# First chunk by pairs of batches, queries' weights on their own, first stores between the loads

### What is the reference?

```python
x = x + attn(layernorm(x), ...)      # 16 heads, two softmaxes of head size 8 each, o = a1 - lam * a2
x = x + xattn(layernorm(x), ctx, ctx, ...)
x = x + ffn(layernorm(x), ...)       # shared expert, and 2 of 16 routed experts

# attn begins with
qkv = (x @ W_qkv).reshape(B, N, 3, H, 2 * hd)
q, k, v = qkv[:, :, 0], qkv[:, :, 1], qkv[:, :, 2]
scores = einsum('bhqd,bhkd->bhqk', qh, kh) * scale    # for each of the two halves of a head
```

### Which lines change?

The first chunk of x is loaded, measured, scaled and normalised in two pairs of batches, each with its own waits. The queries' half of the weights is loaded ahead of the keys' half; ScalarE rearranges the first product's weights, then copies the turned x, then rearranges the other three. The identity transposes are 22 and three times 3 in place of 36 and three times 4. On the sync queue the first half's stores of first, second and third parts stand between the loads of the small weights and biases, and the six fetches of the first unit's queries stand together ahead of the second half's store of third parts. The semaphores of the returned rows are merged with those of x.

```diff
 KQ = len(PAIRS) * HD
 KM = KQ + 3
 FS = SH // P
-WARM = 36
+WARM, RUNG = 22, 3
 
 AHEAD = 2
 SCATTERS = 4
...
         G = Own(nc.gpsimd, sem("gpsimd_order"))
 
         x_in = [sem(f"x_in{c}") for c in range(NC)]
+        x_pair_in, pair_normal = sem("x_pair_in"), sem("pair_normal")
         ctx_in = [sem(f"ctx_in{c}") for c in range(NC)]
         ctx1_in = sem("ctx1_in")
-        Wqk_loaded, Wv_loaded = sem("Wqk_loaded"), sem("Wv_loaded")
+        Wqk_loaded, Wv_loaded = [sem(f"Wqk_loaded{i}") for i in range(2)], sem("Wv_loaded")
         lam_in, weights_in, biases_in, head_weights_in = (
             sem(n) for n in ("lam_in", "weights_in", "biases_in", "head_weights_in"))
         shared_in, router_in, routed_in = sem("shared_in"), sem("router_in"), sem("routed_in")
...
         xt_put, r_raised, r_acted, r_gated, r_copied, r_lowered, y_put = (
             sem(n) for n in ("xt_put", "r_raised", "r_acted", "r_gated", "r_copied", "r_lowered",
                              "y_put"))
-        rows_back = [sem(f"rows_back{c}") for c in range(NC)]
         rows_known, spare_made = sem("rows_known"), sem("spare_made")
         routed_added, out_stored = sem("routed_added"), sem("out_stored")
 
...
             t.wait_ge(ident_made, 1)
             for _ in range(WARM):
                 t.transpose(ps[:, 0, 0:P], ident[:, :], ident[:, :])
-            for ready in (norm.stated, norm.eps_added, norm.scaled):
-                t.wait_ge(ready, 1)
-                for _ in range(4):
+            for done in range(3):
+                t.wait_ge(pair_normal, done + 1)
+                for _ in range(RUNG):
                     t.transpose(ps[:, 0, 0:P], ident[:, :], ident[:, :])
             turn(norm, 0, 4, xn)
             for i in range(4):
...
                     v.tensor_scalar(tile[:, j, 0:D], X[:, c * CB + j, :], N.mv[:, j, 0:1], N.y[:, j:j + 1],
                                     ALU.subtract, ALU.mult).then_inc(N.normed, 1)
 
+            def stats_of_pair(i):
+                for j in (2 * i, 2 * i + 1):
+                    r = v.bn_stats(norm.st[:, j, :], X[:, j, :])
+                V.mark(r)
+                V.settle()
+                for j in (2 * i, 2 * i + 1):
+                    r = v.bn_aggr(norm.mv[:, j, :], norm.st[:, j, :])
+                r.then_inc((pair_normal, norm.stated)[i], 1)
+
+            def normalize_pair(i):
+                v.wait_ge((pair_normal, norm.scaled)[i], (3, 1)[i])
+                for j in (2 * i, 2 * i + 1):
+                    v.tensor_scalar(xn[:, j, 0:D], X[:, j, :], norm.mv[:, j, 0:1], norm.y[:, j:j + 1],
+                                    ALU.subtract, ALU.mult).then_inc(norm.normed, 1)
+
             def step(ins):
                 V.mark(ins)
                 V.settle()
...
             v.tensor_copy(identb[:, :], ident[:, :]).then_inc(identb_made, 1)
             v.memset(mpart[:, :, :], 0.0).then_inc(mpart_cleared, 1)
             v.memset(ones_of(1), TWO_ONES).then_inc(k_ones[1], 1)
-            v.wait_ge(x_in[0], 16)
-            stats(norm, 0, 0)
-            normalize(norm, 0, 0, xn)
+            for i in range(2):
+                v.wait_ge((x_pair_in, x_in[0])[i], 16)
+                stats_of_pair(i)
+            for i in range(2):
+                normalize_pair(i)
             v.wait_ge(x_in[1], 16)
             stats(norm, 1, 1)
             split(0, 0)
...
                 gate_up(NC - 1, f)
                 for _ in range(ROUTED_WITH_UP[f]):
                     if b % CB == 0:
-                        v.wait_ge(rows_back[b // CB], 16)
+                        v.wait_ge(x_in[b // CB], 32)
                     if b == 0:
                         v.wait_ge(shared_added, CB * (NC - 1))
                     add_routed(b)
...
             for j in range(CB):
                 if b < NB:
                     if b % CB == 0:
-                        v.wait_ge(rows_back[b // CB], 16)
+                        v.wait_ge(x_in[b // CB], 32)
                     add_routed(b)
                     b += 1
                 v.wait_ge(routed_added, 2 * ((NC - 1) * CB + j + 1))
...
             a.wait_ge(ident_made, 1)
             fill(ones_of(0), TWO_ONES, k_ones[0])
             fill(Vp[:, :, :, :, VD:VP].rearrange("p c b h d -> p (c b h) d"), 1.0, v_ones)
-            a.wait_ge(Wqk_loaded, 16)
-            for f in ORDER:
+            for i, f in enumerate(ORDER):
+                if i < 2:
+                    a.wait_ge(Wqk_loaded[f // 2], 16)
+                if i == 1:
+                    put_turned(norm, 0, 4, xT)
                 for k in range(KT):
                     r = a.activation(Wqk[:, k, f, :, :].rearrange("p d (m h) -> p m d h", m=2),
                                      Wqk_in[:, k, f // 2 * D:(f // 2 + 1) * D].rearrange(
                                          "p (m g h d) -> p m g d h", m=2, g=2, d=HD)[:, :, f % 2, :, :], ACT.Copy)
                 r.then_inc(wqk_put, 1)
-            put_turned(norm, 0, 4, xT)
             fill(ones_of(2), TWO_ONES, k_ones[2])
             for i in range(4):
                 put_first(0, i)
...
                 g.wait_ge(N.eps_added, n + 1)
                 g.tensor_tensor(N.y[:, :], N.y[:, :], minus_half[:, :], ALU.pow).then_inc(N.scaled, 1)
 
+            def scale_pair(i):
+                y = norm.y[:, 2 * i:2 * i + 2]
+                g.wait_ge((pair_normal, norm.stated)[i], 1)
+                g.tensor_scalar(y, norm.mv[:, 2 * i:2 * i + 2, 1], EPS, None,
+                                ALU.add).then_inc((pair_normal, norm.eps_added)[i], 1)
+                g.wait_ge((pair_normal, norm.eps_added)[i], (2, 1)[i])
+                g.tensor_tensor(y, y, minus_half[:, 0:2], ALU.pow).then_inc((pair_normal, norm.scaled)[i], 1)
+
             def add_bias(b):
                 g.tensor_tensor(X[:, b, :], X[:, b, :], bp_b[:, :], ALU.add).then_inc(bp_added, 1)
 
...
             g.affine_select(out=ident[:, :], in_=ident[:, :], compare_op=ALU.not_equal, fill=1.0, base=0,
                             pattern=[[-1, P]], channel_multiplier=1).then_inc(ident_made, 1)
             g.wait_ge(filled, 1)
-            scale(norm, 0)
+            for i in range(2):
+                scale_pair(i)
             scale(norm, 1)
             for i in range(4):
                 put_third(0, i)
...
                 q.dma_start(rows(ov, c), rows(X, c)).then_inc(out_stored, 16)
 
             wv = W_qkv.rearrange("(k p) n -> p k n", p=P)
-            q.dma_start(X[:, 0:CB, :], xv[:, 0:CB, :]).then_inc(x_in[0], 16)
-            q.dma_start(Wqk_in[:, :, :], wv[:, :, 0:2 * D]).then_inc(Wqk_loaded, 16)
+            for i in range(2):
+                q.dma_start(X[:, 2 * i:2 * i + 2, :], xv[:, 2 * i:2 * i + 2, :]).then_inc((x_pair_in, x_in[0])[i], 16)
+            for i in range(2):
+                q.dma_start(Wqk_in[:, :, i * D:(i + 1) * D], wv[:, :, i * D:(i + 1) * D]).then_inc(Wqk_loaded[i], 16)
             q.dma_start(rows(X, 1), rows(xv, 1)).then_inc(x_in[1], 16)
             q.dma_start(Wv_[:, :, :], wv[:, :, 2 * D:3 * D]).then_inc(Wv_loaded, 16)
             for c in range(2, NC):
...
                 load(lam[:, i, :], row(w, HD), lam_in)
             for i, w in enumerate((Wq, Wk, Wv, Wf)):
                 load(Wraw[:, i, :, :], w.rearrange("(e p) d -> p e d", p=P), weights_in)
+            store_half(0, 0)
             load(sub_row[:, :], row(subln_w, VD), weights_in)
             for dst, src in ((bp_b, b_proj), (bf_b, bf)):
                 load(dst[:, :], row(src, D), biases_in)
+            store_half(0, 1)
             with nc.allow_non_contiguous_dma(reason="short vectors, once"):
                 load(bq_c[:, :], bq.rearrange("(t p) -> p t", p=P), biases_in)
                 load(bk_c[:, :], bk.rearrange("(t p) -> p t", p=P), biases_in)
                 load(bv_c[:, :], bv.rearrange("(t p) -> p t", p=P), biases_in)
 
-            for i in range(3):
-                store_half(0, i)
+            store_half(0, 2)
             for i in range(2):
                 store_half(1, i)
-            fetch(0, range(2))
+            fetch(0, range(2 * len(Q_RUNS)))
             store_half(1, 2)
-            fetch(0, range(2, 2 * len(Q_RUNS)))
             store_part(1, 0)
             fetch(1, range(9))
             put_max(0)
...
             q.wait_ge(stored[0], 16 * ((NT + 1) // 2))
             q.wait_ge(stored[1], 16 * (NT // 2))
             for c in range(NC):
-                q.dma_start(rows(yg, c), yv[:, c * CB:(c + 1) * CB, :, :]).then_inc(rows_back[c], 16)
+                q.dma_start(rows(yg, c), yv[:, c * CB:(c + 1) * CB, :, :]).then_inc(x_in[c], 16)
             for c in range(NC - 1):
                 put_out(c)
             for b in range((NC - 1) * CB, NB):
```

### Where does the old version spend its time?

How to read it: one execution, slowest core, us unless ns; L and a number is a source line. 1 busy time by engine, 2 the same in 40 slices (tenths; PEclk the granted TensorE clock), 3 DMA queues, 4 the chain that set the end, 5 groups by cost and what they waited for, 6 DMA issues and landing times.

```text
span 528.2 us, 10605 instructions
## 1 busy us (share of the span) xinstructions
PE 510.7 (97%) x3706; PEld 355.8 (67%) x3706; DVE 329.2 (62%) x717; ACT 241.8 (46%) x376; POOL 219.9 (42%) x430
## 2 busy tenths in 40 slices
PE   8988899999999999999999999999999999999998
PEld 7554455546555656665674475467999999999457
DVE  6978877899998996996534752212344444443285
ACT  8346665665665666643504100102555555554110
POOL 2545787577554754504020056850233333333200
PEclk9999998999999999999999999999999999999999
DMA  7984373454551409992199326235343434341472
GB/s 240 250 239 153 102 225 108 148 174 134 144 142 38 163 4 102 254 237 80 42 325 349 122 60 242 98 98 64 73 111 90 110 91 110 91 101 51 157 281 80
DMA packets 92612, 75.05 MB, mean 142 GB/s; under 512 B 49968, under 2 KB 85936, under 8 KB 90768
## 3 DMA queue, kind: packets, MB, share of 16 engines
q1 hardware_dynamic: 88576, 63.19, 45.5%
q0 software_dynamic: 3792, 10.39, 5.4%
q10 hardware_dynamic: 192, 0.79, 0.7%
HBM read 46.87 MB, written 27.08 MB: 140 GB/s over the span
## 4 chain that ended last, share of the span: by engine, by line
PE 72%; DVE 13%; issue 5%; DMA 3%; ACT 3%; SPq 2%; POOL 1%; DVEq 0%; POOLq 0%; ACTq 0%
PE ps L748 17%; PE ps L809 16%; PE ps L761 10%; PE ps L820 8%; PE ps L523 3%; DVE nmax L1003 3%; PE ps L511 2%; PE ps L454 2%; PE ps L650 2%; PE ps L625 2%; PE ps L490 2%; DVE OT L1010 2%; DMA pack_q<-qk_parts 1%; PE ps L827 1%; PE ps L603 1%
## 5 line engine op out<-in xcount | busy, mean ns | idle before, releaser
L809 PEld LDWEIGHTS ps<-xt,Wn 128*128 128x128 f32 x752 | 91.1, 192 | 3.0 <-issue 0.7
L809 PE MATMUL ps<-xt,Wn 128*128 128x128 f32 x752 | 91.5, 275 | 0.1
L1003 DVE TENSOR_REDUCE nmax<-ps 128x8 f32<-128x1024 f32 x64 | 77.5, 1215 | 17.7 <-PE ps L490 16.8
L1787 POOL DMA_INDIRECT y_rows<-yo,goes_to x47 | 45.2, 962 | 85.9 <-DVE yo L1287 85.6
L1507 ACT ACTIVATE prob<-ps 128x1024 f32<-128x1024 f32 x64 | 65.4, 1021 | 26.6 <-PE ps L511 26.5
L1279 DVE TENSOR_TENSOR ht<-sa,ps 128x256 f32<-128x256 f32 x47 | 19.7, 420 | 72.6 <-PE ps L820 70.1
L1604 ACT ACTIVATE sil<-ps 128x512 f32<-128x512 f32 x32 | 19.1, 597 | 95.4 <-PE ps L748 95.3
L1617 ACT ACTIVATE Wn<-W 128x1024 f32 x47 | 49.6, 1057 | 28.2 <-PE ps L761 15.9
L748 PE MATMUL ps<-xT,W2s 128*128 128x512 f32 x128 | 60.4, 594 | 0.2 <-DVE hTs L1202 0.2
L748 PE MATMUL ps<-xT,W1s 128*128 128x512 f32 x124 | 58.8, 596 | 0.7 <-ACT sil L1604 0.6
L761 PE MATMUL ps<-W3s,hTs 128*128 128x256 f32 x256 | 55.9, 379 | 0.0
(11 more groups left out here) (193 smaller groups left out, 790.0 us busy)
## 6 DMA issues: line engine op xcount, KB each, us to landing
W<-in_L_ffn_routed_w_dram SPq DMA_DIRECT2D x16, 512.0 KB, 8.9
pack_q<-qk_parts SPq DMA_DIRECT2D x48, 128.0 KB, 3.1
xg<-x_slots SPq DMA_DIRECT2D x92, 64.0 KB, 2.4
x_slots<-zero SPq DMA_DIRECT2D x11, 512.0 KB, 11.7
qk_parts<-part SPq DMA_DIRECT2D x21, 256.0 KB, 3.0
pack_k<-qk_parts SPq DMA_DIRECT2D x42, 128.0 KB, 3.1
W<-in_L_ffn_routed_w_dram SPq DMA_DIRECT2D x4, 1024.0 KB, 9.0
yg<-y_rows SPq DMA_DIRECT2D x4, 1024.0 KB, 8.7
```

The costliest lines, as they stand in the source:

```text
L809: r = t.matmul(ps[:, 2 + p, h * P:(h + 1) * P], Wn[:, n % 3, k, h * P:(h + 1) * P], xt[:, p, k, :], start=(k == 0), stop=(k == KT - 1))
L1003: v.tensor_reduce(nmax[:, s % 4, a, :, :], ps[:, b:b + 2, :].rearrange("p m (h t) -> p m h t", h=4), AX_X, ALU.max, negate=True).then_inc( ...
L1787: g.indirect_dma_start(out=y_rows, out_offset=bass.IndirectOffsetOnAxis(ap=goes_to[:, n:n + 1].bitcast(U32), axis=0), in_=yo[:, p, :], in_ ...
```

### What were the times without the change?

| | before |
|---|---|
| time, median of 3 | 528.34 us |
| the profiled execution's own time | 529.43 us |
| its span | 528.2 us |
| TensorE busy | 510.7 us (97%) |
| VectorE busy | 329.2 us (62%) |
| ScalarE busy | 241.8 us (46%) |
| GpSimd busy | 219.9 us (42%) |
| sync queue's share of the 16 DMA engines | 45.5% |

### Did it help?

New time over old: 1.0069, so slower.

The changed kernel took 532.55 us (median of 10 executions, 530.67 to 533.89), the kernel before 528.44 us (10 executions). The ratio is 1.0069, with a 95% interval of 1.0053 to 1.0085: slower by 0.5 to 0.9%. One execution of the kernel before (535.31 us) was in a slow state and is left out of all comparisons.

A forecast was written before the change was run, and what follows sets the result against it. TensorE was taken to bound the kernel over the whole span. First scores 1 to 1.5 us sooner, less about half a microsecond for the second unit's later fetches, gave net about 0.9 us: 527.4 us, range 525.7 to 529.2.

The forecast's parts named there:

- The front gets shorter by pairs, the first parts later by 0.7 us.: Opening: first half of x turned about 1.5 us earlier, projections end 1.5 to 2 us earlier, first parts 0.7 us later.
- The last of the seven stores goes out 2 us later.: Sync queue, opening: six loads of 0.4 to 1.0 us between the first half's seven stores make the last 2 us later.
- Asked for together, the six fetches end about when they did and land in about 4 us, with less beside them.: First packs: last fetch issued at about the same time or half a microsecond later, landing in about 4 us, before 6.40.
- The second unit's fetches take back half a microsecond.: Second unit's later fetches, ahead of the first maxima on the same queue, take back about half a microsecond.
- The other side: the first half held back by over 3 us, scores 1.5 us later, 529.8 us.: Strongest opposing case: loads between stores delay the first half over 3 us, key fetches too; scores 1.5 us later, 529.8 us.

### Why was the prediction wrong?

The forecast was a small gain, 527.4 us with 529.2 as its upper end; the kernel became slower by 0.69% (0.53 to 0.85), 532.55 us.

**The main cause is the place of the first half's stores on the sync queue.** With those stores put back behind the loads and all else kept, the kernel took 529.48 us, 1.0013 of the kernel before (0.9992 to 1.0034). With the place alone changed in the kernel before, it took 531.06 us, 1.0038 (1.0011 to 1.0065). With nothing but the front left (pairs of batches, divided weights), adding the place raised the ratio from 0.9986 (0.9965 to 1.0007) to 1.0048 (1.0029 to 1.0067), some 3.3 us. The queue issues in order. It now waits for the first part from 11.67 to 13.44 us with six small loads still behind that wait; they then hold back stores whose data are ready. Between 13 and 21.5 us the DMA engines moved 1.93 MB instead of 2.44, the first packs' fetches started at 23.13 instead of 21.69 us, and the first scores at 35.01 instead of 32.88. The three loads of short bias vectors, put alone between two of these stores, cost nothing that shows (527.56 us, 0.9993, 0.9966 to 1.0020); whether the other three or the standing still matter more is open.

**The step that failed is the landing of the six fetches of the first packs:** forecast at about 4 us for the last, it took 8.37 us, where the kernel before had 6.40. This gain was to pay for the later stores.

Step by step:

- *The front gets shorter by pairs, the first parts later by 0.7 us.* This held. The projection started at 8.40 instead of 9.91 us, and the first part came out at 12.83 instead of 12.02, since ScalarE copied weights for 2.04 us and filled for 1.89 ahead of it. The front alone took 528.06 us, 0.9986 (0.9965 to 1.0007): a gain of about 0.7 us that the interval does not quite clear.
- *The last of the seven stores goes out 2 us later.* The sign was right and the size close: it went out at 19.30 instead of 17.80 us, and the fetches, which wait for its landing, started 1.4 us later here and 1.9 us later with the stores' place alone. What failed is that this was set down as a term that the next step would pay for.
- *Asked for together, the six fetches end about when they did and land in about 4 us, with less beside them.* This is the step that failed outright. The last was issued at 26.59 us, against 26.43 before, as forecast, but took 8.37 us instead of 6.40. These 1.97 us and the 0.16 of the issue are the 2.13 us by which the first scores were late. With the stores put back and the six still together it took 6.20 us, so even then there was no gain to be had; with the stores late and the six fetches split it took 4.30, but was issued at 28.76. The long landing came only where both changes met. What ran beside the six were ScalarE's six fetches of the keys, issued in the same 4 us, as before. Packets of 8 KB as the trace has them, by queue and microsecond (count, median time of one):

```
kernel before  27 to 29 us   ScalarE's queue 18 and 22, 310 ns     (sync queue: 0, then 15, 504 ns)
changed kernel 27 to 29 us   ScalarE's queue 11 and 12, 870-1044 ns (sync queue: 4 and 15, 967 and 640 ns)
```

  With the sync queue's store of the second half between them, the sync queue had no such packets in the two microseconds from 26 to 28; together, ScalarE's packets took about three times as long. Where both queues' packets met in the kernel before, at 24 to 26 us, they were as slow, 772 to 1046 ns. The Trainium skill says in "DMA: Bandwidth & Descriptors", section "Rules for kernel authors", that transfers issued from several engines run on the same 16 DMA engines and interleave; the trace agrees, with 310 ns for a packet without the other queue's fetches and 870 to 1044 ns beside them. With the fetches split again and the late stores kept, the kernel took 531.55 us, 1.0048 (1.0029 to 1.0067) against 1.0069 (1.0053 to 1.0085), some 1.1 us; added to the front alone, asking together took the ratio from 0.9986 (0.9965 to 1.0007) to 1.0013 (0.9992 to 1.0034), some 1.4 us. The intervals of each pair overlap, so that a cost is not shown, but both pairs point to one, and the forecast gain shows in neither.
- *The second unit's fetches take back half a microsecond.* (A unit is the packs of one half of the heads for a chunk.) Too small: the store that they wait for now stands behind the six fetches, and they started at 35.55 instead of 31.20 us.
- *The other side: the first half held back by over 3 us, scores 1.5 us later, 529.8 us.* The mechanism was the one that came true, with a smaller delay (1.4 us) and a larger effect (scores 2.1 us later), because the slower landing came on top.

Each term is the difference between two of the kernels: front -0.7, place of the stores +3.3, fetches together on top of that +1.1 give the 3.6 us (0.69%) by construction; in the other order they are -0.7, +1.4 and +3.0. So the place costs about the same with the fetches split or together.

What stays open is how the late stores reach the end. First scores that come later do not account for it: with the front, the late stores and split fetches they came 0.22 us later than before, and the kernel was 0.48% (some 2.5 us) slower. The changed kernel's profiled execution, the quickest, kept 1.26 us of its 2.7. The granted clock of the executions shows where more lies. The profiled executions with a mean of 0.997 have one stretch at the lower level (0.50) each; by an estimate from that, 0.994 stands for two and 0.990 for three. At 0.994 or below were nine of the changed kernel's ten executions, eight of nine with the fetches split, six of twelve with the stores put back, two of twelve with the front alone, and five of 48 of the kernel before. At one level the kernels lie nearer: at 0.994 the changed kernel took 532.07 us (mean of six), with the fetches split 531.47 (seven), the kernel before 531.16 (three); at 0.997 the changed kernel took 530.67 (one) and the kernel before 529.38 (24). So about 1 us of the 3.6 is there at the same clock, and the larger part goes with more stretches at the lower clock. Behind which waits these stand, and whether they cause the loss or only mark it, no trace shows. Keeping TensorE busy in the wait for the first packs with 32 spare transposes held the clock at 1.00 there, and the kernel took 533.17 us, no less; what the transposes cost is not separated in that number.

### What carries over to other kernels?

An in-order queue pays for a wait with everything that stands behind it: before a store is moved ahead of loads, compare when its data will be ready with when the loads would be done, and let the loads fill times in which no store is ready (three loads put there showed no cost: 527.56 us, 0.9993, 0.9966 to 1.0020). Here, transfers that were issued together did not land together sooner while another queue fetched at the same time (6.20 and 8.37 us against 6.40). When a forecast has a delay and a gain on the same chain, the gain needs a row of its own, and a landing time read from a stretch with other neighbours is not one. When the profiled execution is the quickest and shows little of the loss, compare the other executions at equal granted clock before the trace is taken as the explanation.

### What did the runs show of the hardware?

Two queues that fetched packs of 128 KB at once brought no more bytes in a microsecond than one: from 25 to 33 us the sync queue and ScalarE's queue together moved 0.12 to 0.27 MB in a microsecond in the changed kernel, 0.18 on average, while the sync queue alone, fetching such packs from 34 to 37 us in the kernel before, moved 0.24 to 0.27. TensorE's granted clock fell to the lower level (0.50) behind a wait of 4.21 us; holding it up with spare transposes gained nothing (533.17 against 532.55 us), and TensorE then waited for VectorE's maxima and for transfers at full clock. In 48 executions of the kernel before, the 24 with a mean granted clock of 0.997 took 1.05 us longer on average than the 19 with 1.000.
